# A post-norm decoder layer: pairs written out, scores two pairs ahead, value groups copied once and split by DMA

### What does this kernel compute?

```python
# x (32, 64, 128), ctx (32, 64, 96), all float32
x = layernorm(x + attn(x, key_tokens, value_tokens))        # 512 parameter tokens, gelu instead of softmax
x = layernorm(x + xattn(x, ctx, Wq, Wk, Wv, Wo, bo))        # 16 heads of 64
x = layernorm(x + ffn(x, W1, b1, W2, b2, Wr, br))           # top 1 of 8 experts, 512 wide

def xattn(x, context, Wq, Wk, Wv, Wo, bo):
    q, k, v = x @ Wq, context @ Wk, context @ Wv            # split into heads
    attn = softmax(q k^T / 8)                               # per batch element: 64 x 64 for each head
    return (attn v) @ Wo + bo
```

### Which lines change?

All slots are written out (no loops). Scores run two pairs ahead, directly behind attend; probabilities are transposed into the two banks of the scores; the groups of a slot stand in two runs, the next block's keys ahead of attend and the values of pair p + 2 behind the scores. A value group leaves PSUM in one 128 x 512 copy by ScalarE into a staging slot `z_in`; eight DMAs per pair move its quarters to one of three `z_all` slots. VectorE copies no groups any more. Scores read `x1t_all` directly, without GpSimd's copy. Ranks and the finishing of rows lag two pairs; rows have three buffers. The count for the padding rows moves behind the last slot, and `pad_at` behind the last softmax.

```diff
-        z_all = sb("z_all", [P, 2, 2, 2, HP, D])
+        z_all = sb("z_all", [P, 4, 2, HP, D])
+        z_in = z_all[:, 3, :, :, :]
...
-        HALVES = (ring[1], ring[2])
+        halves = (bank[0], bank[1])
...
+        def keys_of(p):
+            if p >= NT - 3:
+                return []
+            return [(KEYS, p // 2 + 1, g) for g in range(4, 8)] if p % 2 == 0 else [(KEYS, p // 2 + 2, g) for g in range(4)]
+        def values_of(p):
+            return [(VALUES, p + 2, g) for g in range(4)] if p < NT - 2 else []
...
+            def z_apart(p):                                       # SyncE
+                for half in range(2):
+                    sp.wait_ge(kz_ok, number[VALUES, p, 2 * half + 1] + 1)
+                    wait(sp, o2_ps, p - 2)
+                    for b in range(2):
+                        for h2 in range(2):
+                            sp.dma_start(z_all[L * h2:L * (h2 + 1), p % 3, b, 4 * half:4 * half + 4, :],
+                                         z_in[L * b:L * (b + 1), h2, 4 * half:4 * half + 4, :]
+                                         ).then_inc(z_in_ok[p % 3], 16)
...
             def prob_transposes(p):                               # TensorE
+                pe.wait_ge(sub_ok, min(p + 2, NT))
                 pe.wait_ge(pn_ok, p + 1)
...
+            def slot(p):                                          # TensorE
+                if p >= 1:
+                    router_logits(p - 1)
+                if p >= 2:
+                    ranks(p - 2)
+                prob_transposes(p)
+                for g in keys_of(p):
+                    group(number[g])
+                attend(p)
+                if p + 2 < NT:
+                    cross_scores(p + 2)
+                for n, g in enumerate(values_of(p)):
+                    if n == 2:
+                        x2_transpose(p)
+                    group(number[g])
...
+            for n in range(9, 13):
+                if n == 12:
+                    x1_transposes(NB - 1)
+                opening_group(n)
+            cross_scores(1)
+            for n in range(13, OPEN):
+                opening_group(n)
+            for p in range(NT - 1):
+                slot(p)
+            expert_counts(PADDED)
+            fill(bank[5], 6)
+            prob_transposes(NT - 1)
+            fill(bank[5], 3)
+            attend(NT - 1)
...
             def group_copy(n):                                    # ScalarE
...
+                    if g == 0 and at >= 1:
+                        act.wait_ge(z_in_ok[(at - 1) % 3], z_total(at - 1))
+                    m = a(z_in[:, :, 2 * g:2 * g + 2, :], o.rearrange("p (a c d) -> p a c d", a=2, c=2), ACT.Copy)
...
+            def slot(p):                                          # VectorE
+                if p >= 2:
+                    read_ranks(p - 2)
+                if p >= 1:
+                    choose(p - 1)
+                softmax_end(p + 1)
+                if p % 2 == 0 and p // 2 + 2 < CB:
+                    split_ctx(p // 2 + 2)
+                add_x1(p)
+                stats2(p)
+                if p >= 2:
+                    finish_row(p - 2)
+                norm2(p)
+                maxes(p + 2)
+                subtract_max(p + 2)
...
+            maxes(0)
+            subtract_max(0)
+            softmax_end(0)
+            maxes(1)
+            subtract_max(1)
+            for p in range(NT - 2):
+                slot(p)
+            read_ranks(NT - 4)
+            softmax_end(NT - 1)
             add_x1(NT - 2)
             stats2(NT - 2)
+            dve.wait_ge(count_ps, 1)
+            v.tensor_tensor(pad_at[:, :], rank_bank[0:1, :], region_base[0:1, :], ALU.add).then_inc(pad_at_ok, 1)
```

More of the change, by code:

```diff
@@ L238, in build_program @@
         ctxt_hi_ok, ctxt_lo_ok = sem("ctxt_hi_ok"), sem("ctxt_lo_ok")
-        kz_ps, kz_ok, z_ok = sem("kz_ps"), sem("kz_ok"), sem("z_ok")
-        x1t_ok, s_ready, max_ok, sub_ok, exp_ok, sum_ok, pinv_ok, pn_ok = (
-            sem("x1t_ok"), sem("s_ready"), sem("max_ok"), sem("sub_ok"), sem("exp_ok"), sem("sum_ok"),
+        kz_ps, kz_ok = sem("kz_ps"), sem("kz_ok")
+        z_in_ok = [sem(f"z_in_ok{n}") for n in range(3)]
+        s_ready, max_ok, sub_ok, exp_ok, sum_ok, pinv_ok, pn_ok = (
+            sem("s_ready"), sem("max_ok"), sem("sub_ok"), sem("exp_ok"), sem("sum_ok"),
             sem("pinv_ok"), sem("pn_ok"))
@@ L251, in build_program @@
             sem("pos_ok"))
-        scat_ok = [sem("scat_ok0"), sem("scat_ok1")]
+        scat_ok = [sem(f"scat_ok{n}") for n in range(3)]
         count_ps, tab, table_ok = sem("count_ps"), sem("tab"), sem("table_ok")
@@ L293, in build_program @@
         KEYS, VALUES = "keys", "values"
-        opening = ([(0, KEYS, i) for i in range(8)] + [(0, VALUES, 0), (0, VALUES, 1)] +
-                   [(1, KEYS, 0), (0, VALUES, 2), (1, KEYS, 1), (0, VALUES, 3), (0, VALUES, 4)] +
-                   [(1, KEYS, 2), (0, VALUES, 5), (1, KEYS, 3), (0, VALUES, 6), (0, VALUES, 7)])
+        opening = ([(KEYS, 0, g) for g in range(8)] + [(VALUES, 0, g) for g in range(4)] +
+                   [(VALUES, 1, g) for g in range(4)] + [(KEYS, 1, g) for g in range(4)])
@@ new lines, in values_of, with bank_of, was_of @@
+        def values_of(p):
+            return [(VALUES, p + 2, g) for g in range(4)] if p < NT - 2 else []
+        order = opening + [g for p in range(NT) for g in keys_of(p) + values_of(p)]
+        GROUPS = len(order)
+        number = {g: n for n, g in enumerate(order)}
+        def bank_of(n):
+            return opening_ring[n % 5] if n < OPEN else ring[(n - OPEN) % 4]
+        def was_of(n):
+            return max((m for m in range(n) if bank_of(m) is bank_of(n)), default=None)
+        Z_PARTS = 8 * 16
@@ L372, in _, with ctx_load @@
                              ).then_inc(spare_ok, 16)
-            def ctx_load(n, slot):
+            def ctx_load(n):
                 sp.wait_ge(ctxt_lo_ok, n - 1)
[L376 to L380, removed]
+                sp.dma_start(ctxt[:, n % 2, :], ctxt_all[:, 256 * n:256 * (n + 1)]).then_inc(ctx_in_ok[n % 2], 16)
+            def z_apart(p):
[7 more added lines that the diff above has]
+                                         ).then_inc(z_in_ok[p % 3], 16)
+            ctx_load(2)
+            ctx_load(3)
+            z_apart(0)
+            z_apart(1)
+            for p in range(NT - 2):
+                z_apart(p + 2)
+                if p % 2 == 0 and p // 2 + 4 < CB:
+                    ctx_load(p // 2 + 4)
             sp.wait_ge(pad_at_ok, 1)
@@ L390, in _ @@
             sp.wait_ge(spare_ok, 16 * SPARE)
-            for n in range(2):
-                sp.wait_ge(scat_ok[n], 16 * (NT // 2))
+            for n in range(3):
+                sp.wait_ge(scat_ok[n], 16 * len(range(n, NT, 3)))
             def tile_load(i, u):
@@ L468, in rstd, with scatter @@
                 g.tensor_tensor(rs2[:, :], ve2[:, :], minus_half[:, 0:1], ALU.pow).then_inc(rs2_ok, 1)
-            def scatter(p, s):
-                if isinstance(p, int) and p == PADDED:
+            def scatter(p):
+                if p == PADDED:
                     pl.wait_ge(pad_ok, 16 * E)
                 waits_apart(pl, (row_ok, p + 1), (pos_ok, p + 1))
-                at = posi[:, s % 2:s % 2 + 1].bitcast(U32)
+                at = posi[:, p % 3:p % 3 + 1].bitcast(U32)
                 g.indirect_dma_start(out=routed, out_offset=bass.IndirectOffsetOnAxis(ap=at, axis=0),
[L477 to L484, removed]
+                                     in_=row[:, p % 3, :], in_offset=None, bounds_check=last_routed,
+                                     oob_is_err=False).then_inc(scat_ok[p % 3], 16)
             norm_inverses(0)
@@ L496, in _ @@
                 add_bias(n)
[L497 to L506, removed]
+            for p in range(NT - 1):
+                rstd(p)
+                if p >= 2:
+                    scatter(p - 2)
             rstd(NT - 1)
-            scatter(NT - 2, 0)
-            scatter(NT - 1, 1)
+            scatter(NT - 3)
+            scatter(NT - 2)
+            scatter(NT - 1)
             def scatter_out(i, u):
@@ L617, in _, with group @@
             x1_transposes(1)
[L619 to L623, removed]
+            def group(n):
+                kind, at, g = order[n]
+                o = bank_of(n)
+                if was_of(n) is not None:
+                    pe.wait_ge(kz_ok, was_of(n) + 1)
+                if kind == KEYS:
+                    q = at % 2
+                    pe.wait_ge(ctxt_lo_ok, at + 1)
                     for c in range(2):
-                        ah, al = a_hi[:, c, g[2], :], a_lo[:, c, g[2], :]
+                        ah, al = a_hi[:, c, g, :], a_lo[:, c, g, :]
                         half = o[:, 256 * c:256 * (c + 1)]
@@ L638, in group @@
                 m.then_inc(kz_ps, 1)
[L640 to L652, removed]
-            def opening_group(n):
[L655 to L660, removed]
+            def opening_group(n):
```

(225 more changed lines are left out.)

132 lines of the change are left out of this document (57 added, 75 removed).

### What did one profiled run look like?

The page is one execution under the profiler, slowest core; times in us unless marked ns, Lnnn a source line. Parts: engine busy times, 40 slices in busy tenths (PEclk is TensorE's granted clock), DMA queues, the critical chain, the costliest instruction groups (busy, mean ns, idle before and its releaser), DMA issues.

```text
span 294.0 us, 6958 instructions
## 1 busy us (share of the span) xinstructions
PE 273.9 (93%) x2145; PEld 218.5 (74%) x2147; DVE 224.3 (76%) x749; ACT 206.2 (70%) x513; POOL 90.2 (31%) x148
## 2 busy tenths in 40 slices
PE   8999999999999999999999999999786799999950
PEld 4899987876877877876876876876564269999940
DVE  3458995998888887887887887887995627888860
ACT  2895566979878888888878987987564246666630
POOL 4014734001302202202202202202203203888884
PEclk9999999999999999999999999999999599999995
DMA  4999400000000000000000000000460021222110
GB/s 128 368 390 406 93 0 2 0 2 13 10 2 24 13 0 26 9 2 23 13 0 9 9 0 9 9 1 11 119 187 10 20 55 30 77 56 66 44 34 7
DMA packets 13021, 16.74 MB, mean 57 GB/s; under 512 B 1709, under 2 KB 10799, under 8 KB 12736
## 3 DMA queue, kind: packets, MB, share of 16 engines
q1 hardware_dynamic: 11600, 13.98, 14.4%
q0 software_dynamic: 1248, 2.14, 2.3%
q10 hardware_dynamic: 144, 0.26, 0.3%
HBM read 11.61 MB, written 5.22 MB: 57 GB/s over the span
## 4 chain that ended last, share of the span: by engine, by line
PE 75%; POOL 11%; DVE 6%; issue 5%; POOLq 1%; ACT 1%; DVEq 0%
PE b L681 10%; PE b L716 9%; PE b L627 6%; POOL out L515 6%; PE b L635 5%; PE b L628 5%; PE b L629 5%; PE b L576 5%; PE b L637 5%; PE b L636 5%; PE b L538 5%; PE b L693 4%; POOL kp_all L524 4%; PE b L552 1%; PE b L555 1%
## 5 line engine op out<-in xcount | busy, mean ns | idle before, releaser
L332 ACT ACTIVATE z_all<-b 64x256 f32<-64x256 f32 x184 | 69.6, 378 | 6.7 <-PE b L637 3.4
L476 POOL DMA_INDIRECT routed_rows<-row,posi x16 | 16.8, 1049 | 118.9 <-DVE posi L1201 118.5
L901 ACT ACTIVATE kp_all<-b 128x512 f32<-128x512 f32 x64 | 37.6, 596 | 17.2 <-PE b L629 15.5
L627 PE MATMUL b<-ctxt_hi,a_hi 96*128 96x256 f32 x128 | 39.6, 309 | 0.2 <-DVE split L1103 0.2
L628 PE MATMUL b<-ctxt_lo,a_hi 96*128 96x256 f32 x128 | 36.0, 282 | 0.0
L629 PE MATMUL b<-ctxt_hi,a_lo 96*128 96x256 f32 x128 | 36.0, 281 | 0.0
L982 ACT ACTIVATE kp_all<-b,kp_all 128x128 f32<-128x128 f32 x92 | 26.4, 371 | 13.7 <-PE b L814 13.7
L332 DVE COPY z_all<-b 64x256 f32<-64x256 f32 x72 | 29.8, 414 | 5.2 <-PE b L637 4.3
L681 PE MATMUL b<-kp_all,x1t 128*64 128x512 f32 x128 | 31.0, 605 | 1.8 <-POOL x1t L462 1.5
L716 PE MATMUL b<-z_all,pt_sb 128*64 128x128 f32 x512 | 31.5, 276 | 0.4 <-ACT pt_sb L922 0.3
L716 PEld LDWEIGHTS b<-z_all,pt_sb 128*64 128x64 f32 x512 | 27.7, 137 | 4.7 <-issue 2.2
(11 more groups left out here) (140 smaller groups left out, 573.1 us busy)
## 6 DMA issues: line engine op xcount, KB each, us to landing
ew_all<-in_experts SPq DMA_DIRECT2D x1, 2576.0 KB, 15.3
routed_rows<-pad_row SPq DMA_DIRECT2D x8, 264.0 KB, 3.2
w_all<-in_w SPq DMA_DIRECT2D x1, 2048.0 KB, 19.6
kp_all<-routed_rows SPq DMA_DIRECT2D x23, 66.0 KB, 1.9
x_in<-in_x SPq DMA_DIRECT2D x2, 512.0 KB, 7.0
x1t_all<-in_xt SPq DMA_DIRECT2D x3, 256.0 KB, 3.9
ctxt<-in_ctxt SPq DMA_DIRECT2D x8, 96.0 KB, 3.7
z_all<-in_wqt SPq DMA_DIRECT2D x1, 512.0 KB, 7.2
```

Of the source, the lines that this page charges most:

```text
L332: return copy(z_all[L * h2:L * (h2 + 1), q, pair, b, 2 * four:2 * four + 2, :], src, *how)
L627: mm(half, ah, ctxt_hi[:, q, :], start=True, stop=False)
L901: m = a(kp_all[:, q, 2 * g[2]:2 * g[2] + 2, :], bank.rearrange("p (c t) -> p c t", t=256), ACT.Copy)
```

### How fast was the old version?

| | |
|---|---|
| median of 3 runs (range) | 295.97 us (295.7 to 296.59) |
| profiled execution, its time / its span | 295.73 us / 294.0 us |
| PE busy | 273.9 us (93%) |
| DVE busy | 224.3 us (76%) |
| ACT busy | 206.2 us (70%) |
| POOL busy | 90.2 us (31%) |
| chain that ended last, PE's share | 75% |
| ACT copy of a key group, 128 x 512 | 596 ns |
| ACT copies of value parts, 64 x 256 | 184 of 378 ns |
| DVE copies of value parts, 64 x 256 | 72 of 414 ns |
| DVE row maxima of a pair's scores | 1222 ns |
| POOL scatter of a pair | 1049 ns |

### What was expected?

From about 65 to 205 us TensorE's own work was taken to bound the kernel. The terms -2.6 - 1.4 + 3.4 - 1 = -1.6 us led to 294.4 us, range 290.5 to 299.

### What happened to the run time?

New time over old: 1.0215, so slower.

The changed kernel takes 302.53 us (301.68 to 303.3) against 296.13 us, a ratio of 1.0215 with a 95% interval of 1.0176 to 1.0255: slower by some 6 us, where about 2 us faster was forecast. The profiled execution took 303.21 us, its span is 301.5 us.

A forecast was written before the change was run, and what follows sets the result against it.

The forecast's parts named there:

- the opening: Before pair 1's first transposes: the copy waits for pair 0's transfers, the exponential behind it; 3.4 us of idle PE lost.
- the tail: From the last scores to loads of routed rows: about 29.3 us before and after, early softmax mostly lost to pads.
- The steady slots: Middle, about 65 to 205 us: PE stays the bound; 2.6 us gained, about 0.6 us of slack in the subtraction's wait.
- a switch of tile form that goes: Attend running straight into scores: one of two switches per pair goes, 0.2 us x 13 = 2.6 us gained.
- the earlier last scores: End of routing: last scores come two value groups earlier, six 0.23 us matmuls, 1.4 us gained.
- the fillers: Tail: the fillers end earlier, worth about 1 us gained.
- The strongest way to slower: Subtraction misses PE by 0.4 us per slot, or PE idles before the experts at lower clock: 299 us; slower overall 0.34.

### Why was the prediction wrong?

**The main cause.** The new slots are faster, by 5.5 us over twelve pairs, but the opening and the tail take more than that back. The first attend ends 8.9 us later, and 6.3 us of that went when the first exponential was put ahead of a copy that waits for transfers. Between the last attend and the first load of routed rows the kernel takes 5.8 us more, and 4.4 us of that went when the padding rows, which in the new order go out 15 us later, were written at the start. With the exponential moved the changed kernel took 297.52 us, with the padding moved 297.9 us, with both 291.28 us, against 302.53 us as changed and about 296 us before. Two terms of the forecast's sum failed: the opening, put at 3.4 us of idle TensorE and nothing else, and the tail, put at no change.

**The steady slots: right, and too small.** The forecast had PE full in the middle, no stall from scores two pairs ahead, and 2.6 us from a switch of tile form that goes. PE was busy 10 of 10 us in each window from 75 to 205 us, and the gain was 5.5 us: 10.67 us per pair in place of 11.13. The switch is part of it (a key matmul took 0.32 us behind attend, 0.12 us in the new order), and the scores' eight matmuls also got shorter right behind attend, 1.72 us in place of about 1.88. For the end of routing the forecast had 1.4 us from the earlier last scores and 1 us from the fillers; from the 13th attend to the last the kernel took 2.1 us less, and no run takes the two apart.

**The opening: the wait right, what it costs too small.** The forecast saw that pair 1's first copy waits for pair 0's transfers, that the exponential stands behind it, and that the first transposes need the following pair's maxima; it put 3.4 us of idle TensorE on it, an estimate that it gives no rows for. That much came out. The copy waited until 59.43 us, since eight transfers of 128 KB take 6.7 us from the first issue (52.61 us) to the last landing (59.35 us); the first transposes started at 66.21 us, and at 62.48 us with the exponential ahead of the copy: 3.7 us. But the first attend came 8.9 us late, and the forecast had nothing for the other 5.2 us.

Half of that is the clock. TensorE had waited 0.73 and 0.46 us for ScalarE's copies around 60 us; the granted clock fell to 0.50, that is 1.2 GHz, at about 61.7 us, the wait of 1.88 us for VectorE until 66.2 us followed, and it was back at 2.4 GHz at about 71.9 us. In between the transposes took 1.97 us in place of about 1, and the 18 key matmuls behind them 0.21 us each in place of 0.12. From the first transposes to the end of attend that made 8.4 us; with the exponential moved the clock stayed at 1.00 and the same work took 5.8 us. Fillers in those waits kept the clock at 1.00 too and ended the first attend 2.2 us earlier, though the whole time (301.66 us) does not separate that from noise. The Trainium skill, page "TensorE: Matmul & The Clock Gate", section "What's actually happening", says that the throttled state is the default and that activity releases it; the fall after waits and the unchanged clock with fillers agree with that. The stretch at the lower clock is not of one length: with the pad count moved up and with the padding at the start, which leave the opening's order as it is, the first attend ended at 73.83 and 73.60 us in place of 74.63.

The other 2.6 us remain when the exponential is moved. In the kernel after, TensorE's steady run of key matmuls begins 0.8 us later than before (43.52 against 42.69 us), and ahead of the first attend it does 12 key matmuls more and three value matmuls fewer, 0.7 us by their 0.12 and 0.23 us. With the exponential moved it also waits 0.73 us for one copy. No run takes these three away one by one.

**The tail: a row misread.** The forecast took the last scores on the old chain of waits, which end at 205.08 us, for the last pair's. They are the pair before it: the chain leaves PE there for VectorE and GpSimd, and the later scores are not on it. PE's timeline of the kernel before has them:

```profile
211.24 1.94 PE L681 MATMUL b<-kp_all,x1t 128*64 128x512 f32 x8 [1.51 <-POOL x1t L462]
```

So loads of routed rows began 21.2 us behind the last scores before (213.18 to 234.42 us), not 29.3. For the new kernel the forecast said that the pads' address is written 9.8 us behind the last scores and that loads begin about 29.3 us behind them; measured 9.4 and 28.3 us (213.22, 222.61 and 241.56 us). The new tail was read rightly, and the comparison was against the wrong mark: what looked even was a loss of 7 us from there. This is the step that put the tail at nothing.

**What the pads are worth.** In the old order their address was written at 207.61 us, with three attends still to come, and only the 14th scatter met them; the last two waited for their own places (`posi`), as GpSimd's timeline of the kernel before shows:

```profile
228.42 1.03 POOL L476 DMA_INDIRECT routed_rows<-row,posi  x1 [2.20 <-DVE posi L1201]
231.31 0.98 POOL L476 DMA_INDIRECT routed_rows<-row,posi  x1 [1.87 <-DVE posi L1201]
```

In the new order ranks lag two pairs, the count stands behind the last slot and the address behind the last softmax, so all three last scatters queue behind the pads. Moving the count up alone won only 1.5 us: in SyncE's program the pads stand behind the last value transfers, which it issued until 219.66 us. Taking the pads out of the tail won 4.6 us by the medians. The loads then still began 11.6 us behind the last attend, against 10.2 us before; what holds them for that 1.4 us is open.

**The strongest way to slower** was named as a stall of each slot or an idle PE before the experts at 299 us. The slots had no stall. TensorE did idle longer before the experts (it was busy 5.0 of 10 us from 235 to 245 us, at a mean clock of 0.84), but behind late rows, which the forecast had put at nothing; from the first load of routed rows to the end the kernel took 59.9 us against 59.6 before.

**Off the path.** One copy by ScalarE in place of four, and none by VectorE, took 38 and 25 us off their busy times. As forecast this bought nothing where PE is full; what it cost is 128 transfers that keep the DMA engines half busy and SyncE's queue occupied.

### What carries over to other kernels?

Where a buffer is handed over by DMA, look at what stands behind the waiting instruction in its engine's program, above all in the prologue, where nothing hides the wait; moving one exponential ahead of one copy was worth 5 us. A wait of TensorE in such a place can cost more than its idle time: look at the granted clock behind it (here 2.6 us on top of 3.7). When an order is stretched over more pairs, follow each side chain (here the padding rows) to the end and ask what its new start does to the last users. A row on the chain of waits is the last of its kind only on the chain; check it on the engine's own timeline before it becomes a mark.

### What did the hardware show that was not expected?

Transfers from SBUF to SBUF ran at half the rate of the input loads with the DMA engines as busy. In the kernel after, 54 to 58 us:

```profile
DMA packets 495, 0.82 MB, mean 204 GB/s; under 512 B 96, under 2 KB 96, under 8 KB 495
...
q1 hardware_dynamic: 495, 0.82, 93.3%
```

The loads of the inputs moved about 400 GB/s in the page's second to fourth slices. The Trainium skill, page "DMA: Bandwidth & Descriptors", section "Where 436 GB/s comes from", says that for transfers between SBUF and SBUF the fabric's 435 GB/s binds; here the rate was 204 GB/s, and the measurement decides for this form (64 partitions, 2 KB each). The same page, section "Rules for kernel authors", says that two transfers to disjoint partition halves serialize. Here each of the eight quarters has 64 partitions; they went out 0.6 us apart, landed 2.3 us after their issue, and together kept the DMA engines 93% busy. No run moves the same bytes in a transfer of 128 partitions, so what the split costs is not shown.

A scatter issued while the pads go out lands later. In the six kernels that write pads in the tail, the scatter issued beside them took 3.3 to 5.4 us from its issue to its landing (3.4 us in the kernel before, 3.3 in the kernel after, 5.44 with the pad count moved up), and the 13th pair's took 2.4 to 2.5 us in the two kernels with the padding at the start. With the pad count moved up, and with the padding at the start and the exponential moved, VectorE's next write to that row buffer waited for the landing.
